# Down products with tokens on the partitions, scores from raw x, and a new order of a two-layer attention and expert kernel

### What does this kernel compute?

```python
# x (32, 56, 128), ctx (32, 1500, 128), everything float32; LN is a layer norm without weights
x = x + L0_xattn(LN(x), ctx)     # char2sub: softmax(Q(x) K(ctx)^T / sqrt(128)) V(ctx), over 1500 keys
                                 # sub2char: the same from ctx to x, wanted only at the 56 interpolated positions
                                 # gate = sigmoid([char2sub, sub2char] Wg^T + bg); gate*char2sub + (1-gate)*sub2char
x = x + L0_ffn(LN(x))            # 8 experts, top 2, plus a shared expert
    # for e: y += gate_e[:, None] * ((silu(xt @ w1[e].T) * (xt @ w3[e].T)) @ w2[e].T);  z: shared, 256 wide
q, k, v = LN(x) @ wi, ctx @ wi, ctx @ wi
x = x + q + softmax(where(mask, q k^T / sqrt(128), -1e10)) v
x = x + L1_ffn(LN(x))            # 8 experts of 176 hidden rows, top 2, and a shared one of 352 rows
    # weighted by sigmoid(x @ shared_expert_gate_w.T)
```

### What does the change do?

- `dn` and `comb` replace `down`, `inner`, `y` and `yT`: a down product now has `hu` of one pair as its stationary side and the down weights as its moving side, so that the tokens come out on the partitions, up to four units side by side in a bank. Each unit (an expert's tiles, or a group of them) is then added to x on VectorE with the token's gate as its scalar. In layer 1, seven tiles that mix experts are still gated in `hu` and form one unit. `hu` is padded to 64 columns a sample.
- The second attention's scores use x transposed as it is, with the mean of the rows of `wiT` taken out of the weight ahead (`center`). The factor rstd, the scale and the mask's flag go into the step that takes the maxima (`fac`).
- Pair 0 instead of pair 1 has its context transposed on the chip, out of `rows`, which come in six smaller transfers; the order of the transfers is new, and `second_w` comes through SyncE's queue.
- `STEPS` is in a new order, with five warm steps in place of three; which tiles use Tanh is now a list.

```diff
...
-TURNED_HERE = [1]
+TURNED_HERE = [0]
...
-MASKED = -1e10
+MASKED = -1e30
...
+UNITS = [[([t], t) for t in range(E)] + [([E, E + 1], None)],
+         [([0], 0), ([3], 2), ([7], 5), ([10], 7), ([1, 2, 4, 5, 6, 8, 9], None), ([11, 12, 13], E)]]
+GATED_TILES = UNITS[1][4][0]
...
+    warm:0 warm:5 warm:1 stats:0,0 fuse:0 stats:0,1 norm:0,0 norm:0,1 xnT:0,0 flip:0,0,0 xnT:0,1 flip:0,0,1 qk:0
+    flip:0,1,1 qk:1 flipd:0,1,0 flip:0,0,2 flip:0,1,2 score:0,0,0 max:0,0,0 score:0,0,2 max:0,0,2 score:0,0,1 max:0,0,1
+    top:0,0 kc qs exp:0,0,1 exp:0,0,2 fuse:1 s2 turnd:0,0,1 exp:0,0,0 score:0,1,1 score:0,1,0 s2exp turn:0,0,2 max:0,1,1
+    turn:0,0,0 s2mix max:0,1,0 rows score:0,1,2 sum:0,0,1 sum:0,0,2 max:0,1,2 top:0,1 sum:0,0,0 avg:0,0 exp:0,1,2
+    exp:0,1,1 vc p2 on:0,0 center exp:0,1,0 turn:0,1,1 turn:0,1,2 s2c gate:0 c2s:0 mix:0 turn:0,1,0 sum:0,1,1 stats:1,0
+    sum:0,1,0 norm:1,0 sum:0,1,2 penalty avg:0,1 xnT:1,0 any on:0,1 gate:1 c2s:1 mix:1 warm:3 stats:1,1 tile:0,2,0
+    tile:0,9,0 hu:0,2,0 tile:0,8,0 tile:0,0,0 tile:0,1,0 norm:1,1 fuse:2 hu:0,9,0 xnT:1,1 hu:0,8,0 hu:0,0,0 lg:0
+    tile:0,6 tile:0,7 hu:0,1,0 softmax:0 rank:0 tile:0,3 dn:0,0 gates:0 hu:0,3 hu:0,7 comb:0,2,0 hu:0,6 comb:0,1,0
+    comb:0,0,0 tile:0,4 tile:0,5 comb:0,8,0 tile:0,8,1 hu:0,4 hu:0,5 dn:0,2 dn:0,1 comb:0,6,0 hu:0,8,1 comb:0,7,0
+    tile:0,2,1 tile:0,0,1 dn:0,3 comb:0,5,0 comb:0,4,0 tile:0,1,1 comb:0,3,0 hu:0,0,1 hu:0,2,1 xnT:2,0 comb:0,4,1 dn:0,4
+    tile:0,9,1 comb:0,5,1 comb:0,3,1 hu:0,1,1 qw:0 dn:0,5 comb:0,6,1 comb:0,7,1 hu:0,9,1 stats:2,0 dn:0,6 comb:0,8,1
+    score:1,0,2 comb:0,2,1 comb:0,1,1 score:1,0,0 fac:0 score:1,0,1 comb:0,0,1 max:1,0,2 max:1,0,0 xnT:2,1 qw:1
+    max:1,0,1 norm:2,0 top:1,0 exp:1,0,0 stats:2,1 score:1,1,0 score:1,1,2 score:1,1,1 exp:1,0,1 fac:1 max:1,1,0
+    max:1,1,2 max:1,1,1 turnd:1,0,0 turnd:1,0,1 exp:1,0,2 turn:1,0,2 sum:1,0,0 top:1,1 sum:1,0,1 sum:1,0,2 exp:1,1,2
+    exp:1,1,1 avg:1,0 norm:2,1 exp:1,1,0 turnd:1,1,2 on:1,0 turnd:1,1,0 turn:1,1,1 o1:0 sum:1,1,2 sum:1,1,0 sum:1,1,1
+    stats:3,0 norm:3,0 avg:1,1 xnT:3,0 on:1,1 tile:1,11,0 o1:1 warm:2 tile:1,12,0 stats:3,1 tile:1,13,0 tile:1,0,0
+    hu:1,11,0 hu:1,12,0 norm:3,1 xnT:3,1 tile:1,3,0 hu:1,13,0 hu:1,0,0 lg:1 hu:1,3,0 tile:1,7 tile:1,10 tile:1,6
+    tile:1,4 softmax:1 rank:1 tile:1,5 hu:1,7 tile:1,8 hu:1,10 gates:1 hu:1,8 dn:1,1 dn:1,3 tile:1,3,1 hu:1,6 hu:1,4
+    comb:1,3,1 hu:1,5 tile:1,1 tile:1,9 comb:1,3,0 comb:1,2,0 hu:1,1 gt:1 hu:1,3,1 hu:1,9 tile:1,2 hu:1,2 innerd:1,2
+    dn:1,0 comb:1,0,0 innerd:1,4 innerd:1,1 innerd:1,9 innerd:1,5 comb:1,2,1 innerd:1,8 tile:1,12,1 tile:1,11,1
+    comb:1,1,0 tile:1,0,1 tile:1,13,1 innerd:1,6 comb:1,5,0 hu:1,0,1 hu:1,11,1 hu:1,12,1 hu:1,13,1 dn:1,2 comb:1,4,0
+    dn:1,5 comb:1,0,1 comb:1,5,1 dn:1,4 comb:1,1,1 comb:1,4,1
...
+GROUPS = [
+    [[(0, 0), (1, 0), (2, 0), (8, 0)],
+     [(3, 0), (4, 0), (5, 0)],
+     [(6, 0), (7, 0)],
+     [(3, 1), (4, 1), (5, 1)],
+     [(6, 1), (7, 1)],
+     [(0, 1), (1, 1), (2, 1)],
+     [(8, 1)]],
+    [[(5, 0), (0, 0), (1, 0)],
+     [(2, 0), (3, 0)],
+     [(4, 0)],
+     [(2, 1), (3, 1)],
+     [(4, 1)],
+     [(0, 1), (1, 1), (5, 1)]],
+]
...
+def tail_bank(*tail):
+    return TAILS.index(tail) % len(TAIL_BANKS)
+
+
+def group_of(layer, unit, s):
+
+    return [(q, k) for q, group in enumerate(GROUPS[layer]) for k, one in enumerate(group) if one == (unit, s)][0]
+
+
+def combs_through(layer, unit, s):
+
+    return (len(COMBS[0][s]) if layer else 0) + COMBS[layer][s].index(("comb", layer, unit, s)) + 1
...
+        def await_tail(eng, *tail):
+
+            k = TAILS.index(tail)
+            if k < len(TAIL_BANKS):
+                return
+            kind, layer, which = TAILS[k - len(TAIL_BANKS)]
+            if kind == "sum":
+                eng.wait_ge(on_done, due("avg", layer, which))
+            else:
+                for s in range(PAIRS):
+                    reads = [combs_through(layer, unit, s) for unit, pair in GROUPS[layer][which] if pair == s]
+                    if reads:
+                        eng.wait_ge(comb_done[s], max(reads))
+
+        def hidden(M, t, sl):
+
+            return hu[0:M, t, 2 * sl.start:2 * sl.stop, 0:S]
+
+        def by_sample(tile):
+
+            return tile.rearrange("p (n q) -> p n q", q=S)
...
             sp.dma_start(first_w[:, :], d["first_w"]).then_inc(first_in, 16)
             for c in range(3):
-                load_cols(0, c)
+                for half in range(2):
+                    load_rows(0, half, c)
+            sp.dma_start(second_w[:, 0:n_second], d["second_w"]).then_inc(second_in, 16)
+            sp.dma_start(third_w[:, :], d["third_w"]).then_inc(third_in, 16)
             sp.dma_start(selT[:, :], d["selT"]).then_inc(sel_loaded, 16)
-            for half in range(2):
-                load_rows(1, half)
-            sp.dma_start(third_w[:, :], d["third_w"]).then_inc(third_in, 16)
-            for half in range(2):
-                load_rows(0, half)
+            for c in range(3):
+                load_cols(1, c)
+            for c in range(3):
+                for half in range(2):
+                    load_rows(1, half, c)
             sp.dma_start(up[0][:, :, :], d["up0"]).then_inc(up_in[0], 16)
             sp.dma_start(mask_u8[:, :], d["mask"]).then_inc(mask_in, 16)
-            sp.dma_start(spread0[:, :, :], d["spread0"]).then_inc(spread_in[0], 16)
             sp.dma_start(down[0][:, :, :], d["down0"]).then_inc(down_in[0], 16)
             sp.dma_start(up[1][:, :, :], d["up1"]).then_inc(up_in[1], 16)
-            sp.dma_start(spread1[:, :, :], d["spread1"]).then_inc(spread_in[1], 16)
+            some = slice(GATED_TILES[0], GATED_TILES[-1] + 1)
+            sp.dma_start(spread[:, some, :], d["spread1"][:, some, :]).then_inc(spread_in, 16)
+            sp.dma_start(identb[:, :], d["spread0"][:, 0, :]).then_inc(identb_in, 16)
...
+            def group_of_downs(layer, q):
+
+                pe.wait_ge(zeroed, 8)
+                pe.wait_ge(down_in[layer], 16)
+                await_tail(pe, "dn", layer, q)
+                bank = ps[:, TAIL_BANKS[tail_bank("dn", layer, q)], :]
+                for k, (unit, s) in enumerate(GROUPS[layer][q]):
+                    tiles, _ = UNITS[layer][unit]
+                    for t in tiles:
+                        M = tile_rows(layer, t)
+                        if layer and t in GATED_TILES:
+                            for made in parts("innerd", layer, t, pairs=[s]):
+                                await_copy(pe, made)
                         else:
-                            await_copy(pe, fill_of(*step))
-                else:
-                    for made in parts("tile", layer, t, pairs=pairs_in(sl)):
-                        await_copy(pe, made)
-                mm = pe.matmul(ps[:, SUM_BANKS[b], real_columns(sl)], down[layer][0:M, t, :],
-                               hu[0:M, t, real_columns(sl)], start=first, stop=last)
-                if last:
-                    mm.then_inc(y_done[b], 1)
+                            for made in parts("tile", layer, t, pairs=[s]):
+                                await_copy(pe, made)
+                        mm = pe.matmul(bank[:, k * D:(k + 1) * D], hu[0:M, t, 2 * s:2 * s + 2, :].rearrange("p n q -> p (n q)"),
+                                       down[layer][0:M, t, :], start=t == tiles[0], stop=t == tiles[-1])
+                mm.then_inc(dn_done, 1)
...
-                        pe.wait_ge(third_in, 16)
-                        mm = products_of(name, [(0, D, W["wiT"], W["wiT"])])
+                        pe.wait_ge(center_done, 1)
+                        mm = products_of(name, [(0, D, wiTc[:, :], W["wiT"])])
...
-                    pe.wait_ge(xn_done, due("norm", *at))
-                    transposes(name, [xn[:, s, :] for s in pairs_in(span(*at[1:]))])
+                    if at[0] == 2:
+                        pe.wait_ge(comb_done[at[1]], len(COMBS[0][at[1]]))
+                    else:
+                        for s in pairs_in(span(*at[1:])):
+                            pe.wait_ge(xn_done, due("norm", at[0], s))
+                    transposes(name, [(x if at[0] == 2 else xn)[:, s, :] for s in pairs_in(span(*at[1:]))])
...
-                elif kind == "on" and at[0] == 0:
+                elif kind == "on":
                     copy(name, onT[:, columns(span(at[1]))])
+                elif kind == "qw":
+                    copy(name, qk[:, columns(span(*at))])
...
+                elif kind == "center":
+
+                    wait_apart(third_in, 16)
+                    step(dve.bn_stats(center_stats[:, :], W["wiT"]), wait_apart)
+                    step(dve.bn_aggr(center_mv[:, :], center_stats[:, :]))
+                    dve.tensor_scalar(wiTc[:, :], W["wiT"], center_mv[:, 0:1], None, ALU.subtract).then_inc(center_done, 1)
+                elif kind == "fac":
+
+                    s, = at
+                    dve.wait_ge(rstd_done, due("stats", 2, s))
```

(147 more changed lines are left out.)

147 lines of the change are left out of this document (49 added, 98 removed).

### Where does the old version spend its time?

The page is one execution under the profiler, slowest core; times in us unless marked ns, Lnnn a source line. Parts: engine busy times, 40 slices in busy tenths (PEclk is TensorE's granted clock), DMA queues, the critical chain, the costliest instruction groups (busy, mean ns, idle before and its releaser), DMA issues.

```text
span 103.6 us, 1914 instructions; the slowest of 8 cores (100.2 to 103.6 us)
## 1 busy us (share of the span) xinstructions
PE 92.5 (89%) x652; PEld 71.4 (69%) x652; DVE 57.3 (55%) x210; ACT 40.4 (39%) x105; POOL 12.2 (12%) x33
## 2 busy tenths in 40 slices
PE   6879999799999987889998689799997799999990
PEld 6769723595388965789997321348885799998980
DVE  0230207489793686877774653364435779868211
ACT  3111100893363502574522330969131458454310
POOL 6020020000000002200211210000002200006900
PEclk9999999999999999999999975999999999999999
DMA  1999999999999997000000000000000000000001
GB/s 28 225 261 285 295 356 323 347 331 335 318 335 325 330 257 214 17 0 0 0 6 3 0 0 0 0 0 0 6 3 0 0 0 0 6 0 0 0 0 51
DMA packets 3384, 12.06 MB, mean 116 GB/s; under 512 B 336, under 2 KB 1872, under 8 KB 3120
## 3 DMA queue, kind: packets, MB, share of 16 engines
q1 hardware_dynamic: 3088, 11.03, 34.1%
q10 hardware_dynamic: 288, 0.92, 3.1%
HBM read 11.82 MB, written 0.13 MB: 115 GB/s over the span
## 4 chain that ended last, share of the span: by engine, by line
PE 76%; DVE 11%; issue 4%; DMA 3%; POOL 2%; ACT 1%; DVEq 0%; ACTq 0%; POOLq 0%
PE ps L512 18%; PE ps L483 14%; PE ps L468 12%; PE ps L474 10%; PE ps L534 9%; PE ps L501 8%; DMA x_in<-in_x 3%; POOL rstd L444 2%; PE ps L669 2%; DVE any_col L865 2%; DVE xn L810 2%; DVE stats L799 1%; PE ps L544 1%; DVE mv L802 1%; DVE on L915 1%
## 5 line engine op out<-in xcount | busy, mean ns | idle before, releaser
L512 PE MATMUL ps<-xnT,up 128*128 128x112 f32 (+2 forms) x136 | 21.5, 309 | 0.7 <-issue 0.7
L512 PEld LDWEIGHTS ps<-xnT,up 128*128 128x128 f32 (+1 forms) x136 | 19.6, 189 | 1.1 <-issue 1.0
L483 PE MATMUL ps<-cols,qk 128*64 128x500 f32 x48 | 15.3, 762 | 0.9 <-DVE qk L1047 0.9
L534 PE MATMUL ps<-hu,down 128*128 128x112 f32 (+2 forms) x64 | 11.9, 320 | 0.4 <-POOL hu L459 0.4
L501 PE MATMUL ps<-rows,pT 125*64 125x128 f32 (+1 forms) x192 | 12.0, 276 | 0.0
L501 PEld LDWEIGHTS ps<-rows,pT 125*64 125x64 f32 (+1 forms) x192 | 10.3, 137 | 1.0 <-issue 0.7
L1015 DVE SCALAR_TENSOR_TENSOR hu<-sg,ps 128x112 f32<-128x112 f32 (+2 forms) x34 | 9.9, 315 | 2.1 <-ACT sg L749 1.7
L534 PEld LDWEIGHTS ps<-hu,down 128*128 128x128 f32 (+1 forms) x64 | 9.8, 191 | 1.0 <-POOL hu L459 0.6
L444 POOL TENSOR_TENSOR rstd<-var,minus_half 128x1 f32<-128x1 f32 (+1 forms) x7 | 4.0, 571 | 52.1 <-DVE var L804 52.1
L749 ACT ACTIVATE sg<-ps 128x224 f32<-128x224 f32 (+2 forms) x25 | 7.4, 318 | 5.8 <-PE ps L512 5.3
L459 POOL TENSOR_TENSOR hu<-hu,gate_rows 128x224 f32<-128x224 f32 (+1 forms) x10 | 5.5, 563 | 25.1 <-ACT gate_rows L694 25.1
(11 more groups left out here) (143 smaller groups left out, 119.6 us busy)
## 6 DMA issues: line engine op xcount, KB each, us to landing
rows<-in_ctx SPq DMA_DIRECT2D x4, 768.0 KB, 15.8
up<-in_up SPq DMA_DIRECT2D x1, 1760.0 KB, 28.1
cols<-in_ctxT SPq DMA_DIRECT2D x3, 500.0 KB, 10.3
up<-in_up SPq DMA_DIRECT2D x1, 1280.0 KB, 20.3
down<-in_down SPq DMA_DIRECT2D x1, 896.0 KB, 27.9
second_w<-in_second_w ACTq DMA_DIRECT2D x1, 770.0 KB, 8.3
down<-in_down SPq DMA_DIRECT2D x1, 640.0 KB, 22.7
spread<-in_spread SPq DMA_DIRECT2D x1, 336.0 KB, 27.3
```

The costliest lines, as they stand in the source:

```text
L483: mm = pe.matmul(ring(name)[HALF * half:HALF * half + HALF, 0:CHUNK], qk[:, s * PAIR + HALF * half:s * PAIR + HALF * half + HALF], cols[:, ...
L512: mm = pe.matmul(ring(name)[0:M, part * n:part * n + n], up[layer][:, part, t * 128:t * 128 + M], xs, start=True, stop=True)
L534: mm = pe.matmul(ps[:, SUM_BANKS[b], real_columns(sl)], down[layer][0:M, t, :], hu[0:M, t, real_columns(sl)], start=first, stop=last)
```

### What were the times without the change?

| | us |
|---|---|
| time, median of 3 runs | 105.82 (105.28 to 116.05) |
| span of the profiled execution, slowest core | 103.6 |
| spans of the eight cores | 100.2 to 103.6 |
| TensorE busy / weight loads | 92.5 (89%) / 71.4 (69%) |
| VectorE busy | 57.3 (55%) |
| ScalarE busy | 40.4 (39%) |
| GpSimd busy | 12.2 (12%) |

### What was predicted before the run?

The prediction took TensorE to bound the kernel, busy for 92.5 of 103.6 us. Its terms, -1 - 1.2 - 1.5 - 1.5 + 1 = -4.2 us, led from 105.8 to 101.6 us, range 98.8 to 104.6 us.

### Did it help?

Faster: a run takes 10.3% less time than it did.

The changed kernel takes 0.8975 of the time before, interval [0.8909, 0.904]: 94.37 and 95.05 us against 105.28 to 106.25 us, some 11 us less. The ratio leaves out one execution of the kernel before (116.05 us) and two of the changed one (104.86 and 106.17 us), in which four and two cores show a granted clock of 0.83 to 0.85 and take 11 to 13 us longer; the median over all four of the changed kernel would be 99.95 us.

A forecast was written before the change was run, and what follows sets the result against it.

The forecast's parts named there:

- Waits between the layers: Before pair 0's first score of layer 1, nine steps shrink to transpose, copy, product, copy, which other products can cover: -1.5 us.
- The start: Pair 0's rows stop sharing the first transfers with `second_w`; their transposes fill TensorE's waiting: about -1.5 us, least certain term.
- VectorE's giveback: First expert stage: VectorE, already 65 to 80% busy, gets weighted adds, so late hidden tiles give back about 1 us.
- TensorE's work: Down products +1.6 us, fewer spread products -1.9 us, transposes and mask product gone -0.7 us: net about -1 us.
- the gain at the end: After the last down product, one or two weighted adds replace 1.6 us with copy and transpose: -1.2 us.

### Why was the prediction wrong?

It forecast faster, 101.6 us in a range from 98.8 to 104.6 us. The kernel takes about 94.7 us, 0.8975 of the time before. The direction was right; the sum had 4.2 us where 11 us were to be had. The step that failed most is the price of the waits between the layers.

**The main cause of the outcome** is that TensorE, which bounds the kernel, waits less and runs less at half its rate, around the layer boundary and at the start. With the scores from the normalized x put back alone (its statistics and norm ahead of the transpose, and the transpose later in the order), the kernel lost 4.1 us of the gain; with the old start put back alone, 3.3 us; with both put back 4.6 us of the gain remained, for the down products, the weighted adds and the order. The parts add up to more than 11 us, as they overlap in the stretches at half rate.

**Waits between the layers, forecast 1.5 us: the largest miss.** The step counted TensorE's idle time before pair 0's first scores (1.7 us of the ten from 50 to 60 us) and no more. The first expert stage and the attention behind it became 7.3 us shorter. Three things were left out.

- Pair 1 has the same chain. With the norm back in the path, the transpose of pair 1 waited 1.00 us, and the second attention grew by 0.8 us beside 1.65 us in the first expert stage.
- The clock, though the slices of the page before showed it at 0.7 and 0.5 right behind that idle time. The kernel before with its waits filled by products of ones, and nothing else changed, held its clock: the twelve score instructions of pair 0 took 2.73 instead of 4.37 us, and the second attention shrank from 20.5 to 18.7 us.
- The chain over the transposed y, which ended the first expert stage too, was counted only at the kernel's end. That it matters here is argued and not shown by itself: with the norm still in the path, the new down products and order took the first expert stage from 19.07 to 16.62 us, 2.45 us less; leaving layer 0's gating out of the kernel before gave 0.9 of them, and the other 1.5 us were not split between the transposed y and the order.

Which part of the change kept the clock up stays open. The kernel before lost it on all eight cores, behind two stretches of 2 us in which TensorE was busy for 1.17 and 1.11 us (core 1). The kernel before without layer 0's gating kept it on all eight, although TensorE was busy for only 0.66 of 2 us at one point (core 6). The changed kernel with the scores from the normalized x lost it on six cores, and with the old start as well on two, with much the same waits on every core. So less idle time goes with fewer falls, but a given wait does not say whether the clock will fall. By the Trainium skill, "TensorE: Matmul & The Clock Gate", section on the HAM clock gate, the clock of the array is set by how busy it has been, at 1.2 or at 2.4 GHz. The trace agrees on the two levels here: the granted clock read 1.00 up to 60 us and 0.50 at 62 to 64 us.

**The start, forecast 1.5 us: it was 3.3 us, and one of its two reasons was misread.** The first reason was that pair 0's rows no longer share the first transfers with `second_w`. In the kernel before, pair 0's scores did not need the rows: its transposed context came from memory, and its first scores started at 10.8 to 12.4 us, no later than the 11.5 to 14.3 us of the changed kernel. The second reason, that the transposes fill TensorE's waiting, is where the time went. With the old start put back, the first scores took 3.0 to 4.3 us instead of 2.7 us, and the 24 transposes of context came behind them, for 2.8 us; in the changed kernel they end before the first scores. The order of the transfers is what makes that place usable: with `second_w` alone issued early again, TensorE waited 2.11 us for rows, the first hidden tile came 2.8 us later on two cores at full clock, and the spans at full clock grew from a mean of 90.4 to 93.8 us.

**VectorE's giveback, forecast 1 us: it did not come.** VectorE did fill up, to 9.12 of 10 us, and a weighted add took 0.35 us instead of the 0.29 us assumed. But TensorE was busy for all 10 of those 10 us: the order held other products ready. A full engine beside the one that bounds is no cost by itself.

**TensorE's work, forecast -1 us: near that in layer 0, nothing left of it in layer 1.** The busy time fell by 7.1 us, but 4.1 us of that are the scores, the same 48 instructions at a higher rate (15.3 to 11.2 us). For the work itself, count from the start of each product to the start of the next, in the slowest cores. The down products, of which the kernel before had 32 and not 31, took 4.9 us before and 4.8 us after in layer 0, and 5.7 and 6.5 us in layer 1. The products that spread the gates to the hidden rows fell from 0.8 us to none in layer 0, where leaving out all of the gating shortened the stage by 0.9 us, and from 1.4 to 0.7 us in layer 1. The transposes of y went, but a warm step of 0.67 us came into layer 1. That ate the gain at the end, which was 1.2 us as forecast (1.6 to 0.4 us): the second expert stage took 21.0 us against 20.8 us.

### What carries over to other kernels?

Look at the granted clock behind every stretch in which TensorE idles, and price a chain at a stage boundary as its idle time plus what the products behind it lose if they run at half rate; here 1.7 to 1.8 us came on top of 1.7 us. Take the second part as a risk and not as a certainty: the same waits were followed by a lower clock on some cores and not on others. A few products of ones in such a gap are a cheap test of it. Count a chain once for each pair that goes through it. And ask of the first transfers which of them the first real product needs in the new order: 770 KB in the wrong place cost 2.8 us.

### What did the runs show of the hardware?

The granted clock in the records can read 1.00 at the start of a program while TensorE works at half rate. In the kernel before, the twelve instructions of pair 0's first scores, nearly back to back, took 4.78 us on core 1 and 2.74 us on core 4, both with a recorded clock of 1.00. First a window of that line alone on core 1 (PE, PEld, clock, DMA, GB/s), then core 4's timeline:

```profile
12.00:17.00 5.00, 4.69 (x12) 1.25 (x12) 1.00 1.02 341
```
```profile
12.36 2.74 PE L483 MATMUL ps<-cols,qk 128*64 128x500 f32 x12
```

The duration of one instruction shows it too (duration in ns: least, median, most; first the kernel before on core 1, then the changed kernel on core 3):

```profile
L483 PEld LDWEIGHTS ps<-cols,qk x12: 182/231/231, 12.3 to 15.7; 128*64 128x64 f32 x12
L483 PE MATMUL ps<-cols,qk x12: 583/1041/1096, 12.3 to 16.5; 128*64 128x500 f32 x12
...
L512 PEld LDWEIGHTS ps<-cols,qk x12: 132/136/137, 14.3 to 16.0; 128*64 128x64 f32 x12
L512 PE MATMUL ps<-cols,qk x12: 582/582/633, 14.3 to 16.4; 128*64 128x500 f32 x12
```

The same 1041 ns and 231 ns stand in core 1's records at 62 to 64 us, where the granted clock does read 0.50. In the changed kernel the first scores take 2.73 to 2.74 us on all cores, but core 3, the slowest of its cores, still made its transposes of rows at 0.213 us each (2.56 us for twelve) up to 14.3 us, where core 0 took 1.54 us for the same twelve. So which core ends last is partly set by when each of them reaches the full rate. The Trainium skill, "TensorE: Matmul & The Clock Gate", section on the HAM clock gate, says that the first products of a kernel run at 1.2 GHz and that their number varies from run to run; the 2.56 and 1.54 us agree with it.
